# Graph-network layers on 8 cores: messages with pairs on partitions, neighbour sums as selection matmuls, softplus in one function

## What was changed

Messages: the filtered features of 128 pairs become the stationary operand and W2 the moving one, so that pairs lie on the partitions of the result. A unit now holds pairs of both halves of a graph. VectorE multiplies the result by rf, laid out by neighbour and broadcast, with no bias and no adjacency. The squared adjacency becomes a small selection matrix (32 columns) that GpSimd fills from a compact copy of the adjacency, and TensorE sums over the neighbours with it into one bank, in four strips of 32 rows; the bias b2 enters by one more product per tile. The broadcast of the squared adjacency, the gates and the reductions are gone. Softplus is one function, in the messages and in `lead`. The sums come out with nodes on partitions and are transposed at the start of `lead`. The first adjacency tile is loaded in four pieces, the first layer norm uses bn_stats in two halves, and the set-up work is spread over the first tiles. Attention: the inputs of a set are issued in the order of four 32-row tiles into three slots of two banks instead of two. The chains use one PSUM bank instead of two. The planned times are new, and so is the order that they give.

```diff
-Z_BANK, FILL_BANK, N_BANKS = 4, 6, 2
+Z_BANK, FILL_BANK = 6, 7
...
-FILTER_AT, UNIT_US, ATTENTION_AT, TICK_US = 25.613, 4.655, (336.3, 422.0), 2.648
+TILE_AT = (12.0, 50.7, 82.3, 110.7, 139.1, 172.5, 200.9, 229.3, 257.2, 277.5)
+SETS_AT = (322.2, 334.6, 349.4, 361.8, 373.4, 384.0, 394.0, 404.0, 418.8, 430.5)
+LAGS = {"filters": 0.0, "softplus": 1.0, "messages": 3.1, "product": 3.5, "sums": 4.3, "total": 4.7,
+        "inputs": 0.0, "silu": 0.9, "dots": 1.6, "outer": -2.0, "weights": 2.5}
...
-        def gate(n, graph):
...
-            GP.tensor_tensor(by_pair(GATE[k % GATE_BUFS][:]), rf, by_pair(SQ[q % SQ_BUFS][:, graph, :]), ALU.mult
-                             ).then_inc(s_gate, 1)
+        def squares(n):
+
+            tile, part = n // PARTS, n % PARTS
+            before(GP, s_sel, n - PARTS + 1)
+            src = ASM[:, STRIPS * tile:STRIPS * (tile + 1), 2 * part:2 * part + 2, :]
+            lanes = A2[:].rearrange("p s b c -> p s (b c)")[:, :, 68 * part:68 * part + 68].rearrange("p s (b c) -> p s b c", b=2)
+            GP.tensor_tensor(lanes[:, :, :, 0:2], src, src, ALU.mult).then_inc(s_a2, 1)
...
             for graph in range(2):
-                m = 2 * n + graph
-                before(PE, s_prod, m - 1)
-                PE.matmul(post(m), W["W2T"][:], H[n % H_BUFS][:, graph, :], start=True, stop=True).then_inc(s_post, 1)
...
+                before(PE, s_prod, 2 * (n - 1) + graph + 1)
+                for k in range(BLOCKS_A_UNIT):
+                    last = PE.matmul(post(graph)[:, k, :], H[n % H_BUFS][:, graph, k * P:(k + 1) * P], W["W2T"][:],
+                                     start=True, stop=True)
+                last.then_inc(s_post, 1)
...
+        def sums(n):
+
+            tile, part = n // PARTS, n % PARTS
+            PE.wait_ge(s_prod, 2 * n + 2)
+            PE.wait_ge(s_a2, n + 1)
+            if part == 0:
+                before(PE, s_yout, tile)
+            for k in range(2):
+                for st in range(STRIPS):
+                    last = PE.matmul(strip(st), A2[:, st, 2 * part + k, :], PR[n % PR_BUFS][:, st // 2, st % 2 * 2 + k, :],
+                                     start=part == 0 and k == 0, stop=False, skip_group_check=True)
+            last.then_inc(s_sel, 1)
+            if part == PARTS - 1:
+                PE.wait_ge(s_a2c, 2 * (tile + 1))
+                for st in range(STRIPS):
+                    last = PE.matmul(strip(st), A2C[tile % 2][:, st, :], RB2[tile % 2][:, st // 2, :],
+                                     start=False, stop=True, skip_group_check=True)
+                last.then_inc(s_total, 1)
...
             for j in range(2):
                 for u in range(2):
-                    for c in (2 * h, 2 * h + 1):
-                        last = PE.matmul(PS[:, c, (2 * j + u) * P:(2 * j + u + 1) * P],
+                    for c in range(4):
+                        last = PE.matmul(slot(2 * s + c // 2)[:, c % 2, (2 * j + u) * P:(2 * j + u + 1) * P],
...
-        def exps(n):
+        def softplus(n):
             A.wait_ge(s_pre, n + 1)
             before(A, s_post, 2 * (n - H_BUFS + 1))
-            A.activation(H[n % H_BUFS][:], pre(n), ACT.Exp, bias=cols["b1_less"][:]).then_inc(s_exp, 1)
-
-        def logs(n):
-            A.wait_ge(s_exp, n + 1)
-            A.activation(H[n % H_BUFS][:], H[n % H_BUFS][:], ACT.Ln, bias=cols["one_less"][:]).then_inc(s_ssp, 1)
+            A.activation(H[n % H_BUFS][:], pre(n), ACT.Softplus, bias=cols["b1"][:]).then_inc(s_ssp, 1)
...
         def product(n, graph):
...
-            V.scalar_tensor_tensor(PR[q % PR_BUFS][graph][:, cols_of], post(m), cols["b2l"][:],
-                                   GATE[k % GATE_BUFS][:, cols_of], AD, MU).then_inc(s_prod, 1)
-
-        def total(q, graph):
-
-            V.wait_ge(s_prod, 2 * (2 * q + 1) + graph + 1)
-            first = q // 4 * P + graph * NODES + q % 4 * I_ROWS
-            V.tensor_reduce(yT[:, first:first + I_ROWS], by_pair(PR[q % PR_BUFS][graph][:]), AX, AD).then_inc(s_sum, 1)
...
+            V.tensor_tensor(PR[n % PR_BUFS][:, graph], post(graph),
+                            R2[:, tile, graph, :].unsqueeze(1).broadcast_to([P, BLOCKS_A_UNIT, P]), MU).then_inc(s_prod, 1)
+
+        def total(tile):
+
+            V.wait_ge(s_total, tile + 1)
+            V.tensor_copy(YS[:, tile, :], PS[:, Y_BANK, 0:P]).then_inc(s_yout, 1)
```

More of the change, by code:

```diff
@@ L35 @@
 BANK = 512
-GT = 4
-GROUPS = TILES // GT
+SIZES = (4, 4)
+GROUPS = len(SIZES)
+FIRST = tuple(sum(SIZES[:g]) for g in range(GROUPS))
+GROUP_OF = tuple(g for g in range(GROUPS) for _ in range(SIZES[g]))
+GT = max(SIZES)
 COLS = GT * P
@@ L151, with between, at @@
+def between(knots, x):
+    k = int(min(max(x // 1, 0), len(knots) - 2))
+    return knots[k] + (x - k) * (knots[k + 1] - knots[k])
+def at(step, n):
+    lagged = n + LAGS[step]
+    if step in ("inputs", "silu", "dots", "outer", "weights"):
+        return between(SETS_AT, lagged / 4)
+    return between(TILE_AT, lagged / PARTS)
 class Order:
@@ L215, in fill_numbers, with numbered @@
     numbers = {}
-    def fills_of(name):
+    def numbered(name):
         def fills(g):
-            for fill in FILLS[name]:
+            for fill in fills_of(name, g):
                 yield
@@ L223, in fills_of @@
         return fills
-    run("pe", [], {name: fills_of(name) for name in FILLS})
+    run("pe", [], {name: numbered(name) for name in ("lead", "pair", "mix", "last")})
     return numbers
@@ L374, in of_nodes, with row @@
     def of_nodes(col):
-        return col.unsqueeze(2).broadcast_to([P, GT, P])
+        return col.unsqueeze(2).broadcast_to([P, col.shape[1], P])
     def of_pairs(col):
-        return col.unsqueeze(2).broadcast_to([P, GT, NODES])
-    def row(buf):
-        return buf[:].unsqueeze(1).broadcast_to([P, GT, P])
+        return col.unsqueeze(2).broadcast_to([P, col.shape[1], NODES])
+    def row(buf, gt):
+        return buf[:].unsqueeze(1).broadcast_to([P, gt, P])
     def rows_of(c):
@@ L398, in before, with line, bank @@
             engine.wait_ge(s, count)
-    def line(n):
-        return PS[:, FILL_BANK + n % N_BANKS, 0:COLS]
-    def bank(n, width=P):
-        return line(n).rearrange("p (t d) -> p t d", d=width)
+    def line(g, width=P):
+        return PS[:, FILL_BANK, 0:SIZES[g] * width]
+    def bank(g):
+        return line(g).rearrange("p (t d) -> p t d", d=P)
     def free(n):
-        before(PE, s_evac[n % N_BANKS], n // N_BANKS)
+        before(PE, s_evac, n)
     def filled(engine, n):
@@ L413, in taken, with takes, quads_of, quad_bank @@
     def taken(engine, n):
-        engine.wait_ge(s_evac[n % N_BANKS], n // N_BANKS + 1)
-    def takes(n):
-        return s_evac[n % N_BANKS], 1
+        engine.wait_ge(s_evac, n + 1)
+    def takes():
+        return s_evac, 1
     def numbers(chain, g):
-        return {name: number[chain, g, name] for name in FILLS[chain]}
+        return {name: number[chain, g, name] for name in fills_of(chain, g)}
+    def quads_of(g):
+        return [(n, slice(2 * n, min(2 * n + 2, SIZES[g]))) for n in range((SIZES[g] + 1) // 2)]
+    def quad_bank(two):
+        return PS[:, FILL_BANK, 0:(two.stop - two.start) * 2 * P].rearrange("p (t d) -> p t d", d=2 * P)
+    def quads_through(g):
+        return sum((size + 1) // 2 for size in SIZES[:g + 1])
     def two_blocks(buf):
-        return [(slice(0, NODES), buf[0:NODES, :, 0:NODES]), (slice(NODES, P), buf[NODES:P, :, NODES:P])]
+        gt = buf.shape[1]
+        return [(slice(0, NODES), buf[0:NODES, 0:gt, 0:NODES]), (slice(NODES, P), buf[NODES:P, 0:gt, NODES:P])]
     halves = (slice(0, NG), slice(NG, P))
@@ L646, in gp_program @@
                               base=0, pattern=[[-1, P]], channel_multiplier=1), (i_ident, 2))
+        for buf in A2C:
+            then(GP.memset(buf[:], 0.0))
+        then(GP.memset(A2[:], 0.0), (i_zero, 0))
         then(GP.memset(less[:], -LN2), (i_less, 0))
@@ new lines, in squares_in_one @@
+        def squares_in_one(tile):
+            before(GP, s_total, tile - 1)
+            src = ASM[:, STRIPS * tile:STRIPS * (tile + 1)].rearrange("p s b i -> p s (b i)")
+            GP.tensor_tensor(A2C[tile % 2][:], src, src, ALU.mult).then_inc(s_a2c, 1)
+            GP.wait_ge(i_r2, 2 * (tile // (TILES // 2) + 1))
+            GP.wait_ge(i_weights, 1)
+            GP.tensor_tensor(RB2[tile % 2][:], R2[:, tile], rows["b2"][:].unsqueeze(1).broadcast_to([P, 2, P]), ALU.mult
+                             ).then_inc(s_a2c, 1)
@@ L689, in lead @@
             GP.wait_ge(b["c1"], g + 1)
-            GP.tensor_tensor(bSQ[:], row(rows["hb"]), of_nodes(sB("c2")), ALU.mult).then_inc(b["hc"], 1)
+            gt, sB = SIZES[g], small_b(g)
+            GP.tensor_tensor(bSQ[:, 0:gt], row(rows["hb"], gt), of_nodes(sB("c2")), ALU.mult).then_inc(b["hc"], 1)
             GP.wait_ge(b["hc"], g + 1)
@@ L750, in last @@
             GP.wait_ge(f["csq"], 2 * g + 1)
```

(129 more changed lines are left out.)

907 lines of the change are left out of this document (431 added, 476 removed).

## The program it belongs to

```python
# every layer: h = relu(layernorm(x)); x = x + layer(h, adj)
def _L0_gnn_ref(r, e, A, W1, b1, W2, b2, Wa, Wd1, bd1, Wd2, bd2):   # r = h, e = A = adj
    ssp = lambda x: jax.nn.softplus(x) - LN2
    g = jnp.exp(coeff * (e[:, :, :, None] - offsets) ** 2)          # 64 offsets
    h = ssp(jnp.einsum('bijg,fg->bijf', g, W1) + b1)
    Wf = jnp.einsum('bijf,gf->bijg', h, W2) + b2
    rf = jnp.einsum('bjd,fd->bjf', r, Wa)
    Wf = Wf * A[:, :, :, None]
    y = jnp.einsum('bjf,bijf->bif', rf, Wf * A[:, :, :, None])      # so adj squared
    y = ssp(jnp.einsum('bif,df->bid', y, Wd1) + bd1)
    return jnp.einsum('bid,ed->bie', y, Wd2) + bd2

def _L1_gnn_ref(x, mask, ...):
    h = proj(mobius_add(proj(mobius_matvec(W, x, c), c), hyp_bias, c), c)
    x_loc = logmap(x_provide, x_map, c)                             # every pair (i, j)
    a = silu(concat(x_self, x_loc) @ att_w1.T + att_b1)
    adj_att = sigmoid(a @ att_w2.T + att_b2)[..., 0]
    support_t = sum_j adj_att * x_loc * mask
    ...                                                             # an MLP, expmap, logmap0, expmap0

# L2: (D^-1/2 adj D^-1/2 x) @ W + b;  L3: mean over neighbours of x @ Ws, plus x @ Wr, then @ W_upd
```

## Where the time went without the edit

| what | value |
|---|---|
| time, median of 2 runs | 561.65 us |
| profiled execution, its own time | 559.6 us |
| its span (slowest core, core 3) | 557.8 us, the cores 545.2 to 557.8 us |
| mean granted TensorE clock of core 3 | 0.801 |
| busy: TensorE, VectorE, ScalarE, GpSimd | 410.4, 349.8, 330.1, 221.6 us |
| moved by DMA | 68.88 MB |
| GpSimd gates (L665, x64) | 150.3 us |
| VectorE products (L1734, x128), sums (L1741, x64) | 94.6 us, 77.3 us |
| ScalarE exponentials (L1008, x64), logarithms (L1012, x64) | 71.4 us, 73.8 us |
| TensorE messages (L784), filters (L774) | 144.6 us, 82.4 us |
| TensorE attention inputs (L800), dots (L818) | 79.9 us, 45.6 us |
| broadcast of the squared adjacency | x64 transfers of 512 KB |

### Profiler output for the unedited kernel

One profiled execution on the slowest core, in us unless ns is written; L12 is line 12 of the kernel. 1 busy time (PEld: TensorE's weight loads), 2 busy tenths in 40 slices (PEclk: granted clock), 3 DMA queues, 4 the chain that ended last, 5 costly groups with the idle time before them and its releaser, 6 DMA issues.

```text
span 557.8 us, 6574 instructions; the slowest of 8 cores (545.2 to 557.8 us)
## 1 busy us (share of the span) xinstructions
PE 410.4 (74%) x2114; PEld 194.0 (35%) x2114; DVE 349.8 (63%) x813; ACT 330.1 (59%) x406; POOL 221.6 (40%) x170
## 2 busy tenths in 40 slices
PE   0561888999899876677788797889299997673224
PEld 0220322333233411222122454655166664442223
DVE  5320478888778799799998746894002064636743
ACT  2724959999889676175646368575153486332221
POOL 2060187858587532345458420533332232201120
PEclk9976979999999875699689869796755897656557
DMA  6979989989999871347125513072654440210010
GB/s 152 177 196 187 259 204 278 210 254 213 264 210 263 195 236 61 95 137 163 77 75 82 87 31 77 23 151 65 101 73 64 59 78 2 62 33 1 1 28 19
DMA packets 51537, 68.88 MB, mean 123 GB/s; under 512 B 15792, under 2 KB 41648, under 8 KB 50352
## 3 DMA queue, kind: packets, MB, share of 16 engines
q1 hardware_dynamic: 51504, 68.47, 53.6%
HBM read 63.48 MB, written 4.72 MB: 122 GB/s over the span
## 4 chain that ended last, share of the span: by engine, by line
PE 34%; DVE 30%; issue 11%; SPq 9%; DMA 7%; ACT 4%; POOL 3%; DVEq 0%; POOLq 0%; ACTq 0%
PE PS L784 11%; PE PS L800 7%; PE PS L774 6%; DVE f_prod L1734 4%; DVE b_small L1222 4%; DMA f_gauss<-in_adj 3%; PE PS L818 3%; DVE f_small L1222 2%; SPq L473 2%; DVE yT L1741 2%; PE PS L832 2%; SPq L550 2%; POOL f_gate L665 2%; DVE b_small L1226 2%; SPq L514 1%
## 5 line engine op out<-in xcount | busy, mean ns | idle before, releaser
L665 POOL TENSOR_TENSOR f_gate<-rfT,f_sq 128x1024 f32<-128x1024 f32 x64 | 150.3, 2373 | 141.8 <-DVE f_prod L1734 63.9
L784 PE MATMUL PS<-f_h,w_W2T 128*128 128x512 f32 x256 | 144.6, 679 | 31.3 <-DVE f_prod L1734 30.9
L1734 DVE SCALAR_TENSOR_TENSOR f_prod<-PS,c_b2l,f_gate 128x512 f32<-128x512 f32 x128 | 94.6, 743 | 49.5 <-PE PS L784 41.1
L1020 ACT ACTIVATE f_h<-PS,c_att_b 128x1024 f32<-128x1024 f32 x64 | 69.0, 1111 | 53.6 <-PE PS L800 53.5
L800 PE MATMUL PS<-f_gauss,f_sq 32*128 32x128 f32 x1024 | 79.9, 344 | 24.0 <-DMA f_sq<-hw_d 11.1
L774 PE MATMUL PS<-f_gauss,W1two 64*128 64x512 f32 x256 | 82.4, 726 | 13.4 <-ACT f_h L1008 13.4
L800 PEld LDWEIGHTS PS<-f_gauss,f_sq 32*128 32x128 f32 x1024 | 71.2, 241 | 59.0 <-issue 29.2
L784 PEld LDWEIGHTS PS<-f_h,w_W2T 128*128 128x128 f32 x256 | 45.0, 204 | 128.0 <-issue 57.7
L1008 ACT ACTIVATE f_h<-PS,c_b_less 128x1024 f32<-128x1024 f32 x64 | 71.4, 1117 | 23.7 <-PE PS L774 23.7
L1741 DVE TENSOR_REDUCE yT<-f_prod 128x16 f32<-128x1024 f32 x64 | 77.3, 1209 | 0.0
L1012 ACT ACTIVATE f_h<-f_h,c_one_less 128x1024 f32<-128x1024 f32 x64 | 73.8, 1154 | 0.1
(11 more groups left out here) (249 smaller groups left out, 401.7 us busy)
## 6 DMA issues: line engine op xcount, KB each, us to landing
f_sq<-adj_sq SPq DMA_DIRECT2D x64, 512.0 KB, 11.6
f_gauss<-in_adj SPq DMA_DIRECT2D x14, 1024.0 KB, 14.7
f_sq<-hw_d SPq DMA_DIRECT2D x128, 64.0 KB
f_gauss<-in_adj SPq DMA_DIRECT2D x4, 512.0 KB, 7.7
hw_d<-b_xc SPq DMA_DIRECT2D x4, 256.0 KB, 3.9
hw_d<-b_sq SPq DMA_DIRECT2D x4, 256.0 KB, 5.3
b_x<-in_x SPq DMA_DIRECT2D x2, 256.0 KB, 5.3
x_d<-b_x SPq DMA_DIRECT2D x2, 256.0 KB, 2.8
```

The costliest lines, as they stand in the source:

```text
L665: GP.tensor_tensor(by_pair(GATE[k % GATE_BUFS][:]), rf, by_pair(SQ[q % SQ_BUFS][:, graph, :]), ALU.mult).then_inc(s_gate, 1)
L784: PE.matmul(post(m), W["W2T"][:], H[n % H_BUFS][:, graph, :], start=True, stop=True).then_inc(s_post, 1)
L1020: A.activation(SI[p % SI_BUFS], PS[:, first:first + 2, :].rearrange("p b n -> p (b n)"), ACT.Silu, bias=cols["att_b1"][:]).then_inc(s_silu, 1)
L1734: V.scalar_tensor_tensor(PR[q % PR_BUFS][graph][:, cols_of], post(m), cols["b2l"][:], GATE[k % GATE_BUFS][:, cols_of], AD, MU).then_inc(s_ ...
```

## On the chip

Slower: a run takes 12.1% more time than it did.

The changed kernel takes 632.78 us (median of 11 runs, 626.05 to 655.87), the kernel before 564.49 us in the same series: a ratio of 1.1205, with a 95% interval of 1.1155 to 1.1255. It is slower by 12%. Some executions of every one of these kernels run a few per cent longer while the cores of one die show a lower granted clock; the ratios leave those out. The profiled execution took 631.03 us, its span is 629.3 us (core 0).

The account below looks back on a forecast made before the run. The prediction took the message stage to be bound first by transfers, then by TensorE, with group 1's chain following. From 562 us it took 10 for messages, 16 for attention inputs and 10 for group 0's delay: about 526 us, between 494 and 564.

Parts of the forecast that it names:

- group 0 no longer in group 1's way: Attention of group 1: group 0 no longer delays group 1, perhaps 10 us more gained.
- Step 1: Message stage: 4.4 us of TensorE per unit, start about 20 us earlier, end near 300 to 310 us, 5 to 15 gained.
- Step 2: Group 1's attention: inputs from 3.0 to about 2 us per set, 16 us, and perhaps 10 more without group 0's delay.
- Step 3: Tail after the attention weights, 481 to 558 us: keeps its work; one bank for the chains costs little of it.
- Step 4: Group 0's first two chains among the messages: no term or size in the forecast, which counted only group 1's path.
- The way to the other side: Message stage: TensorE clock near 0.8 instead of 0.9, stage 350 us, kernel about 585 us; chance of slower 0.12.

## Looking back

### Why the prediction was wrong

The forecast was 526 us, a gain of some 36 us, from three terms: messages 10, attention inputs 16, group 0 no longer in group 1's way 10; and the tail, all that follows the attention weights of group 1, was to keep its length. Measured were 632.78 us against 564.49 us.

**Main cause.** The new plan of times puts the chains of small steps in series. Every engine takes its instructions in the order of that plan, so a step that is ready waits for all that stands ahead of it. In the changed kernel the attention weights of group 1 are ready at 483 us, but their store stands behind group 0's final output and starts at 544.4 us; before, it started right behind the weights. From the weights to the end it takes 146.0 us instead of 76.1 us. In the same way group 0's first two chains, which ran among the messages, now run mostly after them: attention starts at 365 us, 75 us after the last message; before it began at once (315 us). With other planned times alone, and otherwise the changed kernel as it is, it took 571.72 us, and its ratio to before went from 1.1205 to 1.0132: the order is worth 61 of the 68 us. With the late order of the tail alone put into the kernel before, that kernel took 613.98 us, some 50 us more.

**Second cause.** The chains have one PSUM bank instead of two. In the kernel before, with one order of the tail, one bank instead of two took the time from weights to end from 82 to 102 us on the middle core, and the whole kernel from a ratio of 1.0514 to 1.1042. In the order of the changed kernel that stretch took 130 us with the kernel before's two banks and 146 us in the changed kernel; that these 16 us are the bank's fits, but the changed kernel with two banks was not run.

The Trainium skill, "PSUM — Partial Sum Buffer", section "Engine vs sequencer instructions", says that the queues of ScalarE, VectorE and GpSimd are strict FIFO. This case's trace agrees for VectorE: between 200 and 240 us of the changed kernel it was busy 16.20 of 40 us, and yet the result of group 0's first chain was stored at 310.9 us only; with only planned times changed it was stored at 244.6 us. The late store of the weights stood in another queue, that of SyncE.

**Step 1, messages: 4.4 us of TensorE per unit, a start 20 us earlier, stage end 300 to 310 us. Mechanism right, size off.** Removing the broadcast of squares took the DMA share from 0.97 to 0.25, and TensorE became the limit, as said. A unit took 3.62 us. The products with the features stationary took 1.98 us from start to start, no more than in the old form; the estimate of 2.3 us came from a stretch in which one group of four was timed alone. The sixteen short instructions of the sums took 0.58 us, not 0.9 to 1.1. The first product came at 28.0 us, 12 us earlier (40.1 before). The stage ended at 290.1 us, 24.3 us earlier than before; with group 0's chains put back among the messages it ended at 301.8 us.

**Step 2, attention: about 1 us less per set and group 0 out of the way, 26 us in all. Mechanism right; the size was met, in part by luck.** The inputs of a set on the chain took 2.09 us (3.10 before), and from the first input of group 1 to its last it took 48 us (429.6 to 478.0) instead of 72 us (404.3 to 476.7): 24 us. But group 0's `mix` had left this stretch for the tail, which grew by 70 us. With planned times changed so that it ran among these sets again, the stretch took 65 us (408.7 to 473.4), a gain of 8 us. The Trainium skill, "TensorEngine Tiling (Array Packing)", section "Key Properties", says that different tiles can load weights and multiply in parallel; the two durations, 2.09 and 3.10 us, agree.

**Step 3, the tail keeps its work, so its length, and one bank costs little of it. Wrong: this step failed.** The work was kept, and the length nearly doubled, by 69.9 us. The forecast booked 10 us for group 0 leaving group 1's way and nothing for the place to which its `mix` went. A stretch of chains is as long as the order lets the chains overlap, and the single bank adds to it. By the runs above, the order accounts for some 53 us (77.7 to 130.5 us on the middle core, with two banks) and the single bank, as far as known, for the other 16; in another order of the tail it measured 20 us. The plan was in the diff: group 1's `mix` on VectorE stood at 517 to 557 inside group 0's `last` (502 to 564); most of it now stands at 483 to 516, behind it (451 to 471).

**Step 4, left out: group 0's chains stay hidden in the messages.** The forecast took this for granted and counted only what group 1 gains. The stretch from the end of the messages to the first store of group 1's u, the result of its second chain, grew from 66.7 to 116.5 us. This too could be read from the plan: the first chain of group 0 on VectorE moved from 208 to 245, among messages planned to about 337, to 186 to 286, most of it after 259, where the messages are planned to about 266. Even with these chains put back, group 1's attention started at 408.7 us, 4 us later than before, though the messages ended 12.6 us earlier; why group 1's first two chains take longer stays open.

**The way to the other side that was named, a lower clock in the messages (585 us), didn't happen.** The granted clock was 1.00, the 2.4 GHz level, from 80 to 280 us. The Trainium skill, "TensorE: Matmul & The Clock Gate", Part 1, gives 2.4 GHz for a busy array and 1.2 GHz for an idle one, and the rows agree: 1.00 where TensorE was busy 197.4 of 200 us, and 0.50 where it was busy 1.63 of 20 us. By the forecast's own terms a stage of 350 us that starts at 20 us would end 56 us later than before, which with the 26 us of attention gives some 592 us.

### What to carry to other kernels

When a kernel's order of steps is planned by hand, read the diff of the plan before that of the arithmetic: for each chain, note which other chain or stage it overlaps before and after, and count a chain that loses its overlap at its full length. Count the gain of a stage apart from what it gains because a chain has left it: here 24 us of attention became 8 us when the chain came back. A step that is ready long before it starts, with nothing but order ahead of it (weights made at 483 us, stored at 544 us), is the sign in the trace. A buffer shared by dependent steps, such as one PSUM bank in place of two, is priced in the stretch that holds nothing but such steps; here it was 20 us of 102. Saved work in a stage is worth its time only if the serial chains behind the stage keep their cover.

### What was not expected of the hardware

- TensorE kept a granted clock of 1.00 for 200 us in which it was busy all but 2.6 us of the 200 (80 to 280 us), while the kernel before, with gaps between its products, had 0.62 between 200 and 240 us. In the serial tail, busy 13.60 of 40 us, it had 0.50, and eight instructions of 128x128 took 2.09 us; right behind the attention (at 480.26 us) eight took 1.13 us. The tail of the kernel before was no better off: a clock of 0.60 from the weights to the end, and 2.07 to 2.09 us for eight such instructions.
- Sixteen instructions with 32 columns stationary and 128 moving took 0.64 us, 40 ns each, where sixteen with 128 columns stationary took 2.05 us.
- Softplus in one function doesn't share a table with the Gaussians' exponential: 31 table loads of 1283 ns stand ahead of softplus and exponential passes, 40 us of ScalarE. It had the time, since it was idle for 61.9 us ahead of its softplus passes, waiting for the filters.
